# Spectral layers: the fourth component of the first quaternion product moves from POOL to VectorE

### What does this kernel compute?

```python
def _to_quaternion(x):
    p1 = jnp.diff(x, axis=1, prepend=x[:, :1])
    p2 = jnp.roll(x, 1, axis=2)
    p3 = jnp.cos(x)
    return jnp.stack([x, p1, p2, p3], axis=-1)

def _hamilton(a, b):
    ...
    return jnp.stack([a0 * b0 - a1 * b1 - a2 * b2 - a3 * b3, a0 * b1 + a1 * b0 + a2 * b3 - a3 * b2, a0 * b2 - a1 * b3 + a2 * b0 + a3 * b1, a0 * b3 + a1 * b2 - a2 * b1 + a3 * b0], axis=-1)

def _attention(x, aw, ab, pw, pb):
    B, S, _ = x.shape
    qkv = (x @ aw + ab).reshape(B, S, H, 3 * HD)
    q, k, v = jnp.split(qkv, 3, axis=-1)
    qk = _hamilton(_to_quaternion(q), _to_quaternion(k))
    qkv_p = _hamilton(qk, _to_quaternion(v))
    f = jnp.fft.fftn(qkv_p.astype(jnp.complex64), axes=(-3, -2))
    out = jnp.fft.ifftn(f * _spectral_filter(S), axes=(-3, -2)).real
    a = out[..., 0] * (1.0 + 0.1 * _modulation(S))
    return a.reshape(B, S, E) @ pw + pb

def _layer(x, p):
    ...
    x = x + _attention(_layernorm(x, ln1w, ln1b), aw, ab, pw, pb)
    h = _layernorm(x, ln2w, ln2b)
    h = jax.nn.gelu(h @ fw + fb, approximate=False) @ mw + mb
    return x + h
```

### Which lines change?

POOL's functions `multiply` and `multiplied`, their tile `cross` and their semaphore go. VectorE computes component 3 in the same way as the others: after the norm's `part_turns(c + 2)` and before the statistics of chunk c+3. The count of VectorE's steps a chunk goes from 28 to 35; POOL keeps the differences and the roots.

```diff
-        cross = sb("cross", [P, 4, ST, D])
...
-        HAM = 28
+        HAM = 35
         hamilton = signal("hamilton", HAM)
-        crossed = signal("crossed", 7)
...
-                    def multiply(c, u):
-
-                        pool.wait_ge(cosined.sem, cosined.at(c, 2))
-                        pool.wait_ge(crossed.sem, crossed.at(c - 1, 7))
-                        for j in range(4):
-                            pool.tensor_tensor(cross[:, j, :, :], part_of(u, j, 0), part_of(u, 3 ^ j, 1),
-                                               ALU.mult).then_inc(crossed.sem, 1)
-
-                    def multiplied(c):
-                        pool.wait_ge(crossed.sem, crossed.at(c, 4))
-                        pool.tensor_tensor(cross[:, 0, :, :], cross[:, 0, :, :], cross[:, 1, :, :],
-                                           ALU.add).then_inc(crossed.sem, 1)
-                        pool.tensor_tensor(cross[:, 2, :, :], cross[:, 2, :, :], cross[:, 3, :, :],
-                                           ALU.subtract).then_inc(crossed.sem, 1)
-                        pool.wait_ge(crossed.sem, crossed.at(c, 6))
-                        pool.wait_ge(hamilton.sem, hamilton.at(c - 1, HAM))
-                        pool.tensor_tensor(comp[:, 3, :, :], cross[:, 0, :, :], cross[:, 2, :, :],
-                                           ALU.subtract).then_inc(crossed.sem, 1)
...
                     def body(c, u):
-                        multiply(c + 1, 1 - u)
                         differences(c + 2, u)
-                        multiplied(c + 1)
                         norm_c.on_pool(pool, c)
                         norm_a.on_pool(pool, c + 3)
...
                     SIGNS = [(ALU.subtract, ALU.add, ALU.subtract), (ALU.add, ALU.subtract, ALU.add),
-                             (ALU.subtract, ALU.add, ALU.add)]
+                             (ALU.subtract, ALU.add, ALU.add), (ALU.add, ALU.subtract, ALU.subtract)]
...
                         for i in range(4):
-                            if i < 3:
-                                dve.wait_ge(hamilton.sem, hamilton.at(c, 7 * (i + 1)))
-                            else:
-                                dve.wait_ge(crossed.sem, crossed.at(c, 7))
+                            dve.wait_ge(hamilton.sem, hamilton.at(c, 7 * (i + 1)))
...
-                    for i in range(3):
+                    for i in range(4):
                         multiply(0, 0, i)
...
                         multiply(c + 1, 1 - u, 2)
                         part_turns(c + 2)
+                        multiply(c + 1, 1 - u, 3)
                         norm_a.on_vector(dve, c + 3)
                         multiply_last(c + 1, 1 - u)
```

More of the change, by code:

```diff
@@ L2352, in _ @@
                     diffed.start(pool)
-                    crossed.start(pool)
                     def differences(c, u):
@@ L2384, in _ @@
                     norm_a.on_pool(pool, 2)
-                    multiply(0, 0)
-                    multiplied(0)
                     def body(c, u):
-                        multiply(c + 1, 1 - u)
                         differences(c + 2, u)
-                        multiplied(c + 1)
                         norm_c.on_pool(pool, c)
@@ L2603, in multiply_last @@
                         for i in range(4):
-                            if i < 3:
-                                dve.wait_ge(hamilton.sem, hamilton.at(c, 7 * (i + 1)))
-                            else:
-                                dve.wait_ge(crossed.sem, crossed.at(c, 7))
+                            dve.wait_ge(hamilton.sem, hamilton.at(c, 7 * (i + 1)))
                             dve.tensor_tensor(comp[:, i, :, :], comp[:, i, :, :], part_of(u, i, 2),
                                               ALU.mult).then_inc(hamilton.sem, 1)
-                        dve.wait_ge(hamilton.sem, hamilton.at(c, 23))
+                        dve.wait_ge(hamilton.sem, hamilton.at(c, 30))
                         dve.tensor_tensor(comp[:, 0, :, :], comp[:, 0, :, :], comp[:, 1, :, :],
                                           ALU.subtract).then_inc(hamilton.sem, 1)
-                        dve.wait_ge(hamilton.sem, hamilton.at(c, 25))
+                        dve.wait_ge(hamilton.sem, hamilton.at(c, 32))
                         dve.tensor_tensor(comp[:, 2, :, :], comp[:, 2, :, :], comp[:, 3, :, :],
@@ L2616, in multiply_last @@
                         dve.wait_ge(w_mm.sem, w_mm.at(c - 1, 1))
-                        dve.wait_ge(hamilton.sem, hamilton.at(c, 27))
+                        dve.wait_ge(hamilton.sem, hamilton.at(c, 34))
                         dve.tensor_tensor(product[:], comp[:, 0, :, :], comp[:, 2, :, :],
```

### What does the profiler show before the change?

The page is one execution under the profiler, slowest core; times in us unless marked ns, Lnnn a source line. Parts: engine busy times, 40 slices in busy tenths (PEclk is TensorE's granted clock), DMA queues, the critical chain, the costliest instruction groups (busy, mean ns, idle before and its releaser), DMA issues. The chain is left out here.

```text
span 4246.4 us, 68453 instructions
## 1 busy us (share of the span) xinstructions
PE 2975.9 (70%) x15180; PEld 2147.8 (51%) x15181; DVE 2621.4 (62%) x9214; ACT 1767.7 (42%) x4305; POOL 1134.4 (27%) x1506
## 2 busy tenths in 40 slices
PE   4777777608855409968888888377657747756777
PEld 3555555508844308846676676244334424434444
DVE  4677667624435414444444444599779969969994
ACT  3555555403322103335555453145435535544552
POOL 2222222250024250011011000244344434434441
PEclk7777877659977559968888889677767767766778
DMA  4000000011110111100000000000000000000000
GB/s 143 1 1 1 1 1 1 1 40 37 40 34 24 10 42 41 41 29 6 5 8 5 5 6 1 11 0 0 10 0 0 0 10 0 0 10 0 0 0 20
DMA packets 77515, 61.97 MB, mean 15 GB/s; under 512 B 12888, under 2 KB 69440, under 8 KB 77088
## 3 DMA queue, kind: packets, MB, share of 16 engines
q1 hardware_dynamic: 68768, 42.83, 3.4%
q0 software_dynamic: 8576, 17.58, 1.6%
HBM read 35.53 MB, written 24.84 MB: 14 GB/s over the span
## 5 line engine op out<-in xcount | busy, mean ns | idle before, releaser
L2018 ACT ACTIVATE grp_e<-grp_s_all,grp_low 128x256 f32<-128x256 f32 (+1 forms) x512 | 220.3, 449 | 288.6 <-DVE grp_low L2117 287.0
L2117 DVE CUSTOM_DVE_ANT_0 grp_s_all<-grp_ps_s,grp_table 128x256 f32<-128x256 f32 (+1 forms) x512 | 173.6, 355 | 189.9 <-PE grp_ps_s L1931 158.2
L2414 PE MATMUL spec_ps_d<-spec_qkv_w,spec_dT 128*128 128x384 f32 x288 | 192.7, 764 | 86.5 <-POOL spec_dT L2359 44.3
L2447 PE MATMUL spec_ps_h<-spec_c_xT,spec_fc_w 128*128 128x256 f32 x512 | 205.6, 571 | 50.6 <-ACT spec_c_xT L195 50.6
L1953 PE MATMUL grp_ps_o<-grp_v,grp_eT 128*128 128x65 f32 x1536 | 236.7, 295 | 0.2 <-ACT grp_eT L2025 0.2
L1953 PEld LDWEIGHTS grp_ps_o<-grp_v,grp_eT 128*128 128x128 f32 x1536 | 212.6, 209 | 35.3 <-issue 17.9
L2500 ACT ACTIVATE spec_diff<-spec_ps_d 128x384 f32<-128x384 f32 x144 | 70.8, 491 | 383.4 <-PE spec_ps_d L2414 266.7
L744 DVE TENSOR_TENSOR moe_hiddenT<-moe_silu,moe_ps_b 128x512 f32<-128x512 f32 x146 | 100.5, 688 | 199.3 <-PE moe_ps_b L685 191.1
L677 PE MATMUL moe_ps_n<-ident,moe_row 128*128 128x128 f32 x148 | 44.9, 303 | 246.5 <-DMA moe_row<-slots_in 245.4
L2407 PE MATMUL spec_ps_x<-spec_qkv_w,spec_a_xT 128*128 128x408 f32 x288 | 188.9, 752 | 11.7 <-ACT spec_a_xT L195 10.8
L2447 PEld LDWEIGHTS spec_ps_h<-spec_c_xT,spec_fc_w 128*128 128x128 f32 x512 | 142.2, 291 | 97.0 <-issue 38.5
(11 more groups left out here) (371 smaller groups left out, 8565.4 us busy)
## 6 DMA issues: line engine op xcount, KB each, us to landing
moe_row<-slots_in SPq DMA_DIRECT2D x150, 64.0 KB, 1.7
slots_out<-moe_out SPq DMA_DIRECT2D x144, 64.0 KB, 1.5
slots_in<-zeros SPq DMA_DIRECT2D x1, 4800.0 KB, 18.5
moe_w<-in_moe_w SPq DMA_DIRECT2D x2, 2048.0 KB, 10.0
slots_in<-moe_rows_in,moe_slot_now POOLq DMA_INDIRECT x128, 2.2
out<-x SPq DMA_DIRECT2D x1, 2048.0 KB, 8.7
one_found<-slots_out,one_slot_now POOLq DMA_INDIRECT x76, 2.5
grp_found<-slots_out,grp_slot_now POOLq DMA_INDIRECT x64, 2.5
```

What stands on the lines that cost most here:

```text
L2018: act.activation(e[:, t, h, 0:keys(t)], s_all[:, h % 4, 0:keys(t)], ACT.Exp, bias=low[:, t, h:h + 1], scale=-1.0).then_inc(exped.sem, 1)
L2117: dve.tensor_tensor_reduce(s_all[:, h % 4, 0:keys(t)], ps_s[score_bank(t, h // 2, fronted)][h % 2][:, 0:keys(t)], table[:, h, P * t:P * t ...
L2414: pe.matmul(ps_d[:], dT[:, u, t * P:(t + 1) * P], qkv_w[:, :, HD:WRAP], start=True, stop=True).then_inc(d_mm.sem, 1)
L2447: last = pe.matmul(ps_h[i][:, b % 2, :], fc_w[:, b * P:(b + 1) * P], norm_c.xT[:, u, :], start=True, stop=True)
```

### What were the times without the change?

| what | value |
|---|---|
| time, median of 3 (lowest to highest) | 4241.02 us (4232.17 to 4244.46) |
| the profiled execution: its time, its span | 4247.99 us, 4246.4 us |
| busy in the span: TensorE, VectorE, ScalarE, POOL | 2975.9, 2621.4, 1767.7, 1134.4 us |
| busy from 3130 to 4220 us (spectral layers, with the start of the feed-forward stage): TensorE, VectorE, ScalarE, POOL | 783.14, 901.88, 509.97, 441.37 us |

### Did it help?

New time over old: 1.0119, so slower.

The kernel after the change takes 4291.76 us (median; 4283.34 to 4292.96), the kernel before 4240.66 us: a ratio of 1.0119, 95% interval 1.0099 to 1.0139. It is slower, as forecast, and inside the range, but by 51 us where the sum said 30. The rest of the 51 is the difference between the profiled executions and the medians: the one of the kernel before took 4247.99 us.

A forecast was written before the change was run, and what follows sets the result against it. VectorE was taken to bound the kernel in the spectral layers. 168 us added, less 111 and 27 given back, made +30 us: 4271 us, 0.7% slower, between 4238 and 4308; slower by over 0.3% had chance 0.65.

The forecast's parts named there:

- VectorE bounds the kernel, and what is added lies on the path: Spectral layers: VectorE is busy 902 of 1090 us, so the added component costs 68 x 2.47 = 168 us.
- VectorE's long instructions are POOL's doing, and 111 us come back: VectorE's sums and one product, lengthened while POOL multiplies: excess 1.64 us a chunk, 68 x 1.64 = 111 us back.
- The wait behind the gelu goes, 27 us: VectorE's wait for the matmuls behind the gelu: the new component ahead swallows it, 0.4 x 68 = 27 us.
- The waits for the query projection and for the transform cancel, 0.2 us a chunk each: VectorE's query projection wait shrinks, its Hartley transform wait grows, each by about 0.2 us a chunk; they cancel.
- The strongest way to the other side: VectorE regains all 2.1 us a chunk, projection wait vanishes, transform's stays: -16 us, 4225 us; faster by over 0.3%: 0.15.

### Why was the prediction right, and where its sum was too small?

The main cause of the measured slowdown is new waiting of VectorE for TensorE, whose transform ran at half its clock behind an idle time that the change had made. VectorE bounds the spectral layers, and the change gives it 168 us of instructions (68 times 2.47 us). But 144.5 us came back because POOL no longer disturbs it, and 30 us because a wait went: 6.5 us more than was added. What is left is the wait for the transform and for the projection behind it, which grew from 17.3 to 68.3 us. With TensorE kept busy ahead of that transform by six unused matmuls a chunk, the changed kernel took 4251.36 us, 1.0019 of the kernel before, instead of 4291.76 us, 1.0119 of it.

That the forecast was met is therefore in part luck. It expected the loss from what VectorE does, 168 added less 111 and 27 given back, and there the kernel gained a little; the loss came from the waits that it let cancel.

- "VectorE bounds the kernel, and what is added lies on the path": right. The added component measured 2.47 us a chunk, as forecast. With the component left out on every engine the kernel took 4115.45 us, so that POOL's seven instructions cost the kernel 125 to 130 us (by either median of the kernel before, 4240.66 and 4245.32 us), and VectorE's seven cost it 176.
- "VectorE's long instructions are POOL's doing, and 111 us come back": the mechanism was right, the size too small. In the changed kernel VectorE's sums fell from 497, 590 and 566 ns to 416, 416 and 439, and 144.5 us came back over all groups. The forecast had let the differences that stay on POOL keep 0.5 us a chunk; they keep 0.1 us (the 23 ns of the third sum, four times a chunk). Of the 54.9 us that the differences take, VectorE is idle for 21.7 us and in the third sum for 23.8 us. Without the component on any engine they meet more of that sum, and it is at 532 ns.
- "The wait behind the gelu goes, 27 us": right; 30.0 us became 0.0, and with the component left out on every engine it was 37.1 us. The size rested on two waits in 200 us, and that they stood well for the whole was good fortune. The matmuls that it waits for also ran faster after the change (571 to 400 ns in the first of them); what that gave was not measured apart.
- "The waits for the query projection and for the transform cancel, 0.2 us a chunk each": this step failed, and the reason is TensorE's clock. The transform's wait and the one behind it, forecast to grow by about 14 us, grew by 51 us (17.3 to 68.3). The new component stands between the end of TensorE's feed-forward work and the turn that TensorE does next; TensorE idles 3.2 us there, the granted clock falls, and the transform runs at 0.50 of full speed in most chunks, 653 instead of 449 ns a matmul on average. The idle time alone does not do it: in five chunks of the changed kernel the transform ran at 1.00 behind the same gap, and VectorE waited 0.15 us at the two places, where it waited 1.27 us in the 46 at 0.50. The query projection's wait, forecast to shrink by 14 us, hardly did (78.1 to 76.6 us; 64.1 us of either stands at the starts of the layers). With the six unused matmuls in the gap the transform was back at 449 ns, the transform's two waits at 28.9 us and the projection's at 62.7 us, all of it at the starts of the layers, and the kernel was 40 us faster. The same matmuls in the kernel before, whose transform already had the higher clock, made it 37 us slower.

The mis-sized terms partly cancelled: 33.5 us more came back than forecast, and about 50 us more was waited (the transform's 51 instead of 14, and 12 that the projection did not give). With 3 us more from the gelu that leaves 13 us on top of the 30 forecast, the 43 of the rows; the profiled spans differ by 42, the medians by 51 (by 46 with the later timings of the kernel before), and what goes beyond the profiled executions has no row. The strongest way to the other side (4225 us) came true in its first half, since nearly all of the contention went, but it also needed the projection's wait to go and the transform's not to grow.

The Trainium skill, "TensorE: Matmul & The Clock Gate", section "HAM oscillation — how this bites in real kernels", describes a kernel whose matmuls come in bursts with waits between them (there for DMA), so that the gate falls back to half rate and every burst starts slow. The traces agree for most chunks: 0.50 in the transform behind the gap of 3.2 us in 46 chunks of 56, 1.00 where the gap was filled.

### What carries over to other kernels?

Before moving work off a helper engine onto the bounding one, split the price in two: what the helper costs the bounding engine (compare the same instruction while the helper is busy and while it is idle), and what the work costs there in full. Here that was 125 to 130 against 176 us for the kernel as a whole. Then ask which engine waits for the work that grew, and what it does meanwhile: here a TensorE left idle for 3.2 us a chunk mostly came back at half its clock, and the chain behind it became longer just where the bounding engine waits for it.

### What did the runs show of the hardware?

In these traces a VectorE instruction with two inputs in the on-chip memory (SBUF) is held up by a POOL instruction of the same kind and about the same size; one that reads an accumulator bank is not. In the trace of the kernel before, VectorE's 128x256 instructions with two SBUF inputs took 730 ns on average beside POOL's differences, products and sums (470 of them, beside for over 0.1 us) and 418 ns beside no POOL instruction (949); those with one input in a bank took 416 ns (136) and 420 ns (56). The timeline of the kernel before, POOL and VectorE:

```profile
3609.29 0.91 POOL L2367 TENSOR_TENSOR spec_cross<-spec_diff,spec_rows 128x256 f32<-128x256 f32 x1
3609.53 0.41 DVE L2624 TENSOR_TENSOR spec_z<-spec_ps_z,spec_filt 128x256 f32<-128x256 f32 x1
...
3610.16 0.91 POOL L2367 TENSOR_TENSOR spec_cross<-spec_rows,spec_diff 128x256 f32<-128x256 f32 x1
3610.40 0.94 DVE L2591 TENSOR_TENSOR spec_part<-spec_part 128x256 f32<-128x256 f32 x1
```

The filter, which reads the bank `ps_z`, takes 0.41 us inside a POOL product; the sum, which reads `part` twice, takes 0.94 us instead of 0.42. The Trainium skill, "SBUF — State Buffer", section "Who interferes with whom", says the same: an instruction of VectorE with two SBUF inputs contends with one of GpSimd (POOL) that reads SBUF, and one with a single SBUF input, outside the modes that use both ports, does not. Not every POOL instruction does it: POOL's power of 128x2 numbers, 0.73 us long in the kernel after, leaves the VectorE product beside it at 0.41 us; 132 such instructions that ran wholly beside it took 414 ns on average.

```profile
3647.21 0.73 POOL L168 TENSOR_TENSOR spec_a_rstd<-spec_a_var_eps,spec_a_power 128x2 f32<-128x2 f32 x1
3647.29 0.41 DVE L2579 TENSOR_TENSOR spec_comp<-spec_comp,spec_rows 128x256 f32<-128x256 f32 x1
```
